# In every fourth unit, TensorE adds the scaled image by a diagonal matrix and ScalarE copies the sum, in place of VectorE's update

**Profiler page.** How to read it: one execution, slowest core, us unless ns; L and a number is a source line. 1 busy time by engine, 2 the same in 40 slices (tenths; PEclk the granted TensorE clock), 3 DMA queues, 4 the chain that set the end, 5 groups by cost and what they waited for, 6 DMA issues and landing times.

```text
span 1694.0 us, 40240 instructions
## 1 busy us (share of the span) xinstructions
PE 1509.3 (89%) x16336; PEld 595.1 (35%) x16336; DVE 1448.8 (86%) x1522; ACT 1301.4 (77%) x1463; POOL 144.4 (9%) x156
## 2 busy tenths in 40 slices
PE   4899999998677899899989989998998999899896
PEld 2444544444232233233323323332332333233211
DVE  3577676675356999999999999999999999999998
ACT  1355555555256899989989998998999899899997
POOL 2020222222200000100000010000001000100100
PEclk8899999999799999999999999999999999999998
DMA  9999999986960776387277628727762873776034
GB/s 216 204 236 237 254 269 263 274 244 141 254 139 1 184 189 155 73 205 182 69 178 188 162 64 204 181 80 171 187 169 59 204 178 88 161 188 179 5 100 124
DMA packets 92524, 282.08 MB, mean 167 GB/s; under 512 B 13737, under 2 KB 14049, under 8 KB 90337
## 3 DMA queue, kind: packets, MB, share of 16 engines
q1 hardware_dynamic: 83744, 252.92, 61.0%
q0 software_dynamic: 8640, 27.17, 5.6%
HBM read 179.39 MB, written 100.66 MB: 165 GB/s over the span
## 4 chain that ended last, share of the span: by engine, by line
PE 56%; ACT 22%; issue 10%; DMA 4%; POOL 4%; DVE 3%; SPq 1%; POOLq 0%; DVEq 0%; ACTq 0%; PEldq 0%
PE ps L586 32%; ACT y_buf L698 19%; PE ps L548 7%; PE ps L560 6%; PE ps L425 4%; DMA big_h<-x 3%; PE ps L435 3%; POOL g_scratch L750 2%; POOL gt L761 1%; ACT big_f L689 1%; PE ps L482 1%; PE ps L499 1%; PE ps L487 1%; PE ps L525 1%; DVE big_h L931 1%
## 5 line engine op out<-in xcount | busy, mean ns | idle before, releaser
L698 ACT ACTIVATE y_buf<-ps,w_sel 128x1024 f32<-128x1024 f32 x576 | 623.7, 1113 | 68.6 <-PE ps L586 68.6
L931 DVE SCALAR_TENSOR_TENSOR big_h<-y_buf,gate,big_h 128x2048 f32<-128x2048 f32 x288 | 662.4, 2344 | 1.0
L586 PE MATMUL ps<-big_f,w_sel 64*64 64x512 f32 x4608 | 599.5, 606 | 50.6 <-ACT y_buf L698 50.4
L698 ACT ACTIVATE y_buf<-ps,w_cols 128x1024 f32<-128x1024 f32 x288 | 313.0, 1113 | 45.9 <-PE ps L586 45.2
L931 DVE SCALAR_TENSOR_TENSOR big_h<-y_buf,big_h 128x2048 f32<-128x2048 f32 x144 | 326.0, 2286 | 14.7 <-ACT y_buf L698 12.4
L586 PE MATMUL ps<-big_f,w_sh 64*64 64x512 f32 x2304 | 305.6, 607 | 33.7 <-ACT y_buf L698 33.7
L586 PEld LDWEIGHTS ps<-big_f,w_sel 64*64 64x64 f32 x4608 | 136.0, 132 | 422.2 <-ACT y_buf L698 310.8
L919 DVE SCALAR_TENSOR_TENSOR big_h<-big_h,alpha,ps 128x1024 f32<-128x1024 f32 x144 | 183.3, 1273 | 40.1 <-PE ps L548 35.8
L800 DVE CUSTOM_DVE_ANT_0 big_h<-big_h 128x576 f32<-128x576 f32 x256 | 177.9, 754 | 41.2 <-DMA big_h<-x 36.2
L689 ACT ACTIVATE big_f<-ps,febias 128x1024 f32<-128x1024 f32 x144 | 159.4, 1107 | 20.0 <-PE ps L560 20.0
L548 PEld LDWEIGHTS ps<-c_ix,g_all 64*64 64x64 f32 x3840 | 135.8, 134 | 95.7 <-issue 70.1
(11 more groups left out here) (137 smaller groups left out, 692.4 us busy)
## 6 DMA issues: line engine op xcount, KB each, us to landing
big_h<-x SPq DMA_DIRECT2D x128, 576.0 KB, 9.9
big_h<-x SPq DMA_DIRECT2D x144, 512.0 KB, 7.9
out<-big_h SPq DMA_DIRECT2D x144, 512.0 KB, 5.8
g_all<-g_scratch SPq DMA_DIRECT2D x32, 768.0 KB, 11.7
g_scratch<-g_all POOLq DMA_DIRECT2D x84, 256.0 KB, 8.2
g_scratch<-big_h POOLq DMA_DIRECT2D x12, 256.0 KB, 9.5
w_sel<-p_experts SPq DMA_DIRECT2D x32, 32.5 KB, 1.8
y_buf<-k_ws POOLq DMA_DIRECT2D x1, 512.0 KB, 10.9
```

The costliest lines, as they stand in the source:

```text
L586: i = mm(ps[to, 2 * c + q, :], w[rows, :], big_f[rows, v * PAIR + p * BANK:v * PAIR + (p + 1) * BANK], start=True, stop=True)
L698: a(y_buf[m % YBUFS][:, :, c, :], ps[:, 2 * c:2 * c + 2, :], ACT.Gelu, bias=bias).then_inc(s_gelu, 1)
L931: stt(hv, y_buf[m % YBUFS].rearrange("p q j n -> p q (j n)"), 0.5 if i < SBLOCKS else gate[:, k:k + 1], hv, MUL, ADD)\
```

**Starting point.**

- time, median of 3 runs: 1691.97 us (1688.64 to 1692.4)
- profiled execution: 1695.73 us, span 1694.0 us
- TensorE (PE) busy: 1509.3 us, 89% of the span
- VectorE (DVE) busy: 1448.8 us, 86%
- ScalarE (ACT) busy: 1301.4 us, 77%
- GpSimd (POOL) busy: 144.4 us, 9%
- chain that ended last, by engine: PE 56%, ACT 22%, issue 10%, DMA 4%, POOL 4%, DVE 3%
- mean granted TensorE clock: 0.984 of full speed

**Task.**

```python
residual = x
h = _group_norm(x, gn1_w, gn1_b)
h = _afno(h, ...)            # rfft2, 32x32 modes mixed, irfft2, plus its input
h = h + residual             # so h = (1 + scale) * x + inverse transform of the modes
residual = h
h = _group_norm(h, gn2_w, gn2_b)
feats = _gelu(_c1(h, fe_w, fe_b))                     # _c1: 64 x 64 over the channels
shared = sum over 2 of _gelu(_c1(feats, shared_w[s], shared_b[s])) / 2
vals, idx = top_k(gating(feats.mean(axis=(2, 3))), 4) # 4 of 16 experts for each image
out = shared
for e in range(16):
    out = out + _gelu(_c1(feats, expert_w[e], expert_b[e])) * gate_w[:, e]
return out + residual
```

**Modification.** In units 3, 7, 11 and 15 of every image but the first (28 units in all), TensorE, behind the matmuls of the rows, adds `diag(alpha) @ x` into the same two banks with two matmuls of 128 x 128 x 512, and ScalarE copies the sum over the image, two blocks behind the block to which the unit belongs. VectorE leaves out the update of those units, and builds the diagonal matrix once for each image.

```diff
--- before.py
+++ after.py
@@ -115,6 +115,11 @@
     return b * BLOCKS + max((j + 1 for j in range(i) if ORDER[j][0] == n), default=0)
 
 
+def by_scalar(b, v):
+
+    return b > 0 and v % 4 == 3
+
+
 def pairs_behind(m):
     return [(b, v) for b in range(B) for v in range(PAIRS) if block_before(b, v) == m]
 
@@ -161,7 +166,7 @@
     eye = np.eye(P)
     top = (c < C)[:, None]
     named = dict(by=by, bx=bx.reshape(HH, 4 * KR), iy=iy, ix=ix, ws=ws, wx=wx,
-                 grp_top=grp_top, grp_all=same, eye=eye, top=top)
+                 grp_top=grp_top, grp_all=same, eye=eye, top=top, eye_all=eye)
     return {"k_" + n: np.ascontiguousarray(a, dtype=np.float32) for n, a in named.items()}
 
 
@@ -231,12 +236,13 @@
         g_all = sb("g_all", [P, HH, C])
         y_buf = [sb(f"y_buf{n}", [P, 2, 2, BANK]) for n in range(2)]
         con = {name: sb("c_" + name, [P, width]) for name, width in
-               (("ix", W),)}
+               (("ix", W), ("eye_all", P))}
         par = {name: sb("w_" + name, [rows, width]) for name, rows, width in
                (("cols", P, 21), ("sh0", P, C), ("sh1", P, C), ("fe64", P, C), ("g1", P, P), ("ca1", P, E // 2), ("ca2", E // 2, P), ("g2", P, C),
                 ("g3", C, E), ("g3b", P, E))}
         scale2 = sb("scale2", [P, B + 1])
         fe_b = sb("fe_b", [P, C])
+        alpha_b = sb("alpha_b", [P, P])
         febias = sb("febias", [P, B + 1])
         alpha = sb("alpha", [P, B + 1])
 
@@ -540,13 +546,20 @@
             def srows(b, v):
 
                 if v == 0:
+                    if b:
+                        pe.wait_ge(s_par, b + 1)
                     pe.wait_ge(s_gall, (b + 1) * 64)
                 pe.wait_ge(s_h, OPEN + b * PAIRS + v)
                 for y, x, width, at in pieces(v):
                     for p, to in enumerate(halves):
                         for q, k in enumerate(halves):
                             i = mm(ps[to, 4 + q, at:at + width], g_all[k, p * QROW + y, :], con["ix"][k, x:x + width],
-                                   start=True, stop=True)
+                                   start=(at == 0 or not by_scalar(b, v)), stop=not by_scalar(b, v))
+                if by_scalar(b, v):
+                    n = v // 2
+                    pe.wait_ge(s_xl[n % SSEMS], 16 * OPEN + ((b * STEPS + n) // SSEMS + 1) * 32)
+                    for q in range(2):
+                        i = mm(ps[:, 4 + q, :], alpha_b[:, :], h_q[:, q, pair_cols(b, v)], start=False, stop=True)
                 i.then_inc(s_srow, 1)
 
             def fe(b, v):
@@ -697,6 +710,12 @@
                 act.wait_ge(s_add, OPEN + m - YBUFS + 1)
                 a(y_buf[m % YBUFS][:, :, c, :], ps[:, 2 * c:2 * c + 2, :], ACT.Gelu, bias=bias).then_inc(s_gelu, 1)
 
+            def images_behind(m):
+                for b, v in pairs_behind(m):
+                    if by_scalar(b, v):
+                        act.wait_ge(s_srow, OPEN + b * PAIRS + v + 1)
+                        a(h_q[:, :, pair_cols(b, v)], ps[:, 4:6, :], ACT.Copy).then_inc(s_h, 1)
+
             act.wait_ge(s_spec, OPEN + B)
             behind(-1)
             for m in range(B * BLOCKS):
@@ -715,6 +734,8 @@
                 if i == 11:
                     act.wait_ge(s_mm, 5 * b + 1)
                     a(gt[:, 1:2], ps[:, 4, 0:1], ACT.Gelu, bias=bn[:, 1:2], scale=bn[:, 2:3]).then_inc(s_ga, 1)
+                if m >= 2:
+                    images_behind(m - 2)
                 if m > LEAD:
                     behind(m - LEAD - 1)
 
@@ -912,6 +933,8 @@
             def behind(m):
 
                 for b, v in pairs_behind(m):
+                    if by_scalar(b, v):
+                        continue
                     n = v // 2
                     dve.wait_ge(s_xl[n % SSEMS], 16 * OPEN + ((b * STEPS + n) // SSEMS + 1) * 32)
                     dve.wait_ge(s_srow, OPEN + b * PAIRS + v + 1)
@@ -920,6 +943,7 @@
 
             def fe_weights(b):
 
+                ts(alpha_b[:, :], con["eye_all"][:, :], alpha[:, b:b + 1], None, MUL)
                 ts(fe_b[:, :], par["fe64"][:, :], scale2[:, b:b + 1], None, MUL).then_inc(s_par, 1)
 
             def add(m):
```

**Outcome.** The edit cost 4.8% of the run time.

The changed kernel takes 1772.13 us (median of four, 1770.02 to 1775.16) against 1690.91 us for the kernel before on the same chip: ratio 1.0475, 95% interval 1.0455 to 1.0495. That is 81 us more, or 81 / 28 = 2.9 us for each changed unit. The profiled execution took 1771.11 us, with a span of 1769.4 us, 75.4 us above the span before.

A forecast was written before the change was run, and what follows sets the result against it. The prediction took the loop of TensorE and ScalarE to bound the kernel: 1.8 us for matmuls plus 0.6 us for the copy, 2.4 us times 28 units, 67 us on 1692, gives 1759. It forecast 1758 us, range 1738 to 1775.

The forecast's parts named there:

- That VectorE, though the busiest engine, does not pace the kernel: Where the change acts, VectorE, busy 146.38 of 150 us, keeps pace beside a TensorE and ScalarE loop that sets the time.
- That TensorE's added matmuls go onto the chain in full: Two 128x128 matmuls of 512 columns, ahead of a convolution that a GELU waits for, add 1.8 us a unit.
- the 1.72 us of two sets of quarter-array matmuls: Estimate for the added pair on TensorE: four quarter-array matmuls take 0.86 us on the chain, so the pair 1.72 us.
- the 2.6 us a pair of the 128x128 matmuls in the first stage: Dearer price from earlier TensorE matmuls, 7.8 us for three pairs; perhaps with waits in it.
- That ScalarE's copy costs 0.6 us of its 1.1 us: ScalarE's added 128x1024 copy between two GELUs takes about 1.1 us, of which 0.6 us a unit is charged.
- The reason given: At the copy, ScalarE was idle only some tenths of a us, and TensorE's next rows wait for the copy.
- The sum: Matmuls and copy together cost 2.4 us a unit, times 28 units 67 us: 1692 + 67 = 1759 us.
- the 36 us saved on VectorE: 28 updates of 1.27 us leave VectorE, 36 us, nearly all of it off the chain.

**Why the prediction was right, with one term too small.**

- *That VectorE, though the busiest engine, does not pace the kernel.* Right, and shown: with VectorE's update of the 28 units narrowed to almost nothing and nothing put in its place, the kernel took 1691.49 us, ratio 0.9998 (0.9986 to 1.0009) to before. VectorE had been busy 146.38 of 150 us; about 30 us were taken from it, and they came back mostly as waits of its adds for the GELUs (14.2 us in place of 2.5 us in a stretch of 600 us). The Trainium skill's page Perfetto Trace Analysis says, under Identifying the Most-Contended Engine, to rank Vector, Scalar and GpSimd by occupancy and to optimize the engine with the highest one first. Here 30 us less on that engine gave nothing. The measurement decides: the chain of waits, in which VectorE had 3% of the span, pointed the right way.

- *That TensorE's added matmuls go onto the chain in full.* Right in kind; the term was too small. The prediction took 1.8 us for the pair, near the 1.72 us of two sets of quarter-array matmuls. With the matmuls alone added, and the copy on VectorE, the kernel took 1749.44 us, 56.8 us above before, 2.03 us a unit; the chain shows 1.91 us for the pair and 0.16 us more for the convolution behind it, 2.07 us together. The timeline of TensorE in the changed kernel (start, us, engine, what, idle before; PEld is the weight load, L562 the diagonal pair, L599 the convolutions) shows where the excess sits:

```profile
941.44 0.30 PEld L562 LDWEIGHTS ps<-big_h,alpha_b 128*128 128x128 f32 x2
941.44 1.98 PE L562 MATMUL ps<-big_h,alpha_b 128*128 128x512 f32 x4
941.97 0.19 PEld L562 LDWEIGHTS ps<-big_h,alpha_b 128*128 128x128 f32 x1 [0.24 <-issue]
942.40 0.19 PEld L562 LDWEIGHTS ps<-big_h,alpha_b 128*128 128x128 f32 x1 [0.24 <-issue]
...
943.35 0.21 PEld L599 LDWEIGHTS ps<-big_f,w_sel 64*64 64x64 f32 x8 [0.76 <-issue]
943.35 1.95 PE L599 MATMUL ps<-big_f,w_sel 64*64 64x512 f32 x16
```

  These rows merge neighbours; the starts of the single instructions are these. The four instructions of the pair start at 941.44, 941.97, 942.40 and 942.83 us, so 0.53, 0.43 and 0.43 us apart. The convolution's two sets of matmuls follow at 943.35 and 943.83 us, 0.52 and 0.48 us later; in the kernel before, the second set starts 0.43 us after the first. Ahead of the pair, its first instruction starts 0.15 us after the last matmul of the rows, where before the convolution started 0.04 us after it. So inside the pair an instruction takes 0.43 us, four of them 1.72 us, as the quarter-array ones do. The 0.35 us over that lies at the two ends: 0.21 us on the way in (0.11 before the first instruction, 0.10 behind it) and 0.14 us on the way out (0.09 before the convolution, 0.05 inside it). At both ends the weight loads start only with the first matmul, at 941.44 and 943.35 us; in between, each load starts one instruction ahead of its own matmul. Rows, features and convolutions work in quarters of the array, the diagonal pair in all of it. This fits a sentence of the Trainium skill's page TensorEngine Tiling (Array Packing), Key Properties: a change of the tiling mode drains TensorE. That the change of mode is the reason was not tried by itself; that the 0.35 us is there, at both ends, the trace shows. The prediction also had the 2.6 us a pair of the 128x128 matmuls in the first stage before it and set them aside; the measured 2.07 us lies between the two prices.

- *That ScalarE's copy costs 0.6 us of its 1.1 us.* About right: with the copy alone the kernel took 1711.64 us, 19.0 us above before, 0.68 us a unit. The reason given, that ScalarE has little idle time there and that TensorE's next rows wait for the copy, holds too. Two blocks behind the unit, the copy stands between a GELU and the features' GELU; ScalarE had only 0.24 and 0.20 us of idle time in a round of 5.8 us of the kernel before, and with the copy there both the next rows and the next convolution on TensorE wait. The size was in part luck, as two small errors cancel: the copy took 1.01 us, not 1.1, and only about 0.3 us of it was absorbed, not 0.5. With the copy moved one block ahead, between two GELUs, the kernel took 1748.57 us, level with the 1749.44 us without any copy on ScalarE: there the copy costs nothing that can be measured. It runs at that place while TensorE works on the convolution behind the diagonal pair, in a gap that the pair itself opens (ScalarE waited 2.31 us there in the changed kernel, 0.24 us before); whether the copy would be free there without the pair was not tried.

- *The sum.* The prediction's 2.4 us times 28, 67 us, became 2.73 us times 28, 76 us, on the chain, and 81 us between the medians: 1772.13 us against the 1758 forecast, near the upper end of the range of 1738 to 1775. Of the 0.33 us a unit between forecast and chain, 0.27 us is the matmuls' term (2.07 for 1.8) and 0.06 us the copy's. The last 5 us, between the chain and the medians, no view puts anywhere; they lie within the scatter of the runs.

- *The main cause of the result.* The kernel moved work from an engine that paced nothing onto the two that pace it in turns. About 57 us of the loss is the diagonal pair on TensorE's part of the loop, about 19 us the copy on ScalarE's part at a place without slack, and the 36 us saved on VectorE bought nothing.

**What to carry to other kernels.**

An engine that is 98% busy need not be the one that sets the time: look at who waits for it. Where the waits of the two engines beside it named almost only each other, as here, relieving it gave nothing, and work added to those two was paid wherever it fell on the loop. When work must go to an engine of such a loop, put it where that engine waits anyway: the same copy cost 0.7 us a unit at one place and nothing one block earlier. And price full-array matmuls among quarter-array ones with their two ends, not by their columns alone: here a pair cost 2.07 us in place of 1.72 us.

**What the runs showed of the hardware.**

A pair of 128x128 matmuls of 512 float32 columns, four instructions, took 4 x 0.43 us and 0.35 us more at its two ends among 64x64 ones, at a granted clock of 1.00. VectorE's plain copy of 128x1024 out of PSUM took 1.22 us, hardly less than the 1.27 us of its multiply and add with a second operand; ScalarE did the same copy in 1.01 us.
